# The order of tile pairs at the head of a row-chunked graph layer: three chunks alternating for four pairs, smaller x groups, halved first pairs

**Trace summary.** How to read it: one execution, slowest core, us unless ns; L and a number is a source line. 1 busy time by engine, 2 the same in 40 slices (tenths; PEclk the granted TensorE clock), 3 DMA queues, 4 the chain that set the end, 5 groups by cost and what they waited for, 6 DMA issues and landing times.

```text
span 556.9 us, 7178 instructions; the slowest of 8 cores (553.4 to 556.9 us)
## 1 busy us (share of the span) xinstructions
PE 547.0 (98%) x2486; PEld 436.2 (78%) x2486; DVE 407.4 (73%) x773; ACT 346.8 (62%) x512; POOL 188.7 (34%) x175
## 2 busy tenths in 40 slices
PE   8799999999999999999999999999999999999997
PEld 4588878888888888888888888888866665889876
DVE  5565749977778888868786786667559878635897
ACT  3677568866766757756764864454336766728763
POOL 2576669211006042001123210521202341415784
PEclk9999999999999999999999999999999999999999
DMA  8888898899784988994999788895049800950000
GB/s 225 284 293 260 217 329 265 272 309 288 232 258 114 315 272 253 296 317 159 308 291 297 239 280 271 265 259 182 0 151 315 289 1 1 242 212 1 1 1 20
DMA packets 37317, 119.55 MB, mean 215 GB/s; under 512 B 4000, under 2 KB 4768, under 8 KB 37152
## 3 DMA queue, kind: packets, MB, share of 16 engines
q1 hardware_dynamic: 37280, 119.08, 68.6%
HBM read 102.03 MB, written 17.04 MB: 214 GB/s over the span
## 4 chain that ended last, share of the span: by engine, by line
PE 77%; DVE 8%; ACT 5%; DMA 4%; POOL 3%; issue 3%; SPq 1%; DVEq 0%; ACTq 0%; POOLq 0%
PE bank L1333 21%; PE bank L1335 21%; PE bank L1334 20%; PE bank L1517 5%; PE bank L1416 4%; PE bank L1383 3%; DMA VM<-x_dram 2%; DMA raw<-adj_tiles_dram 2%; ACT hT L596 2%; DVE alo L890 1%; DVE hfull L1253 1%; ACT ahi L605 1%; PE bank L1373 1%; POOL rs_y L435 1%; DVE hlo L1261 1%
## 5 line engine op out<-in xcount | busy, mean ns | idle before, releaser
L890 DVE TENSOR_TENSOR alo<-raw,ahi 128x1024 fp32r<-128x1024 f32 x127 | 170.9, 1354 | 96.6 <-ACT ahi L605 96.1
L1333 PE MATMUL bank<-ahi,xhi 128*128 128x512 f32 x512 | 202.2, 395 | 4.3 <-DVE alo L890 3.2
L605 ACT ACTIVATE ahi<-raw 128x1024 fp32r<-128x1024 f32 x127 | 133.4, 1056 | 114.5 <-PE bank L1335 103.5
L1334 PE MATMUL bank<-alo,xhi 128*128 128x512 f32 x512 | 199.5, 390 | 0.0
L1335 PE MATMUL bank<-ahi,xlo 128*128 128x512 f32 x512 | 199.3, 389 | 0.0
L1333 PEld LDWEIGHTS bank<-ahi,xhi 128*128 128x128 f32 x512 | 96.1, 188 | 27.4 <-DVE alo L890 5.4
L1335 PEld LDWEIGHTS bank<-ahi,xlo 128*128 128x128 f32 x512 | 96.1, 188 | 20.5
L1334 PEld LDWEIGHTS bank<-alo,xhi 128*128 128x128 f32 x512 | 96.2, 188 | 20.3 <-issue 0.7
L491 POOL TENSOR_SCALAR rs_v<-mv 128x4 f32<-128x4 f32 x7 | 4.2, 607 | 148.0 <-DVE mv L940 148.0
L515 POOL TENSOR_TENSOR phi<-stage,cp 128x512 fp32r<-128x512 f32 x16 | 22.8, 1428 | 87.1 <-DMA stage<-moe_w_dram 87.1
L578 POOL TENSOR_TENSOR hlo<-hfull,hhi 128x512 fp32r<-128x512 f32 (+1 forms) x24 | 31.2, 1324 | 9.7 <-ACT hhi L795 9.7
(11 more groups left out here) (250 smaller groups left out, 812.4 us busy)
## 6 DMA issues: line engine op xcount, KB each, us to landing
raw<-adj_tiles_dram SPq DMA_DIRECT2D x127, 512.0 KB, 6.9
sens<-adj_tiles_dram SPq DMA_DIRECT2D x16, 512.0 KB, 7.5
sens_dram<-sens SPq DMA_DIRECT2D x16, 512.0 KB, 8.6
wt<-sens_dram SPq DMA_DIRECT2D x8, 1024.0 KB, 11.8
stage<-moe_w_dram SPq DMA_DIRECT2D x16, 256.0 KB, 7.1
parts_dram<-phi SPq DMA_DIRECT2D x16, 256.0 KB, 6.7
parts_dram<-plo SPq DMA_DIRECT2D x16, 256.0 KB, 7.5
w1hi<-parts_dram SPq DMA_DIRECT2D x4, 512.0 KB, 21.3
```

What stands on the lines that cost most here:

```text
L605: act.activation(ahi[n % R1][:, :], raw[n % A1][:, :], ACT.Copy).then_inc(hi_ready, 1)
L890: dve.tensor_tensor(alo[n % R1][:, :], raw[n % A1][:, :], ahi[n % R1][:, :].bitcast(f32), ALU.subtract).then_inc(lo_ready, 1)
L1333: pe.matmul(dst, whi, mhi, start=start, stop=False)
L1334: pe.matmul(dst, whi, mlo, start=False, stop=False)
```

**Timings so far.**

- measured time, median of 3 runs: 560.04 us (559.26 to 580.16)
- span of the profiled execution, slowest core: 556.9 us
- spans of the 8 cores: 553.4 to 556.9 us
- busy share: TensorE 98%, VectorE 73%, ScalarE 62%, GpSimd 34%
- granted TensorE clock: 1.000 on every core
- the costliest matmul lines (of a unit): 512 matmuls each, 395, 390 and 389 ns
- idle of TensorE before the first of these lines: 4.3 us, of it 3.2 us until a low part of adj was there

**Computes.**

```python
def _cxin_conv(x, a, eps, W, b):
    ax = a @ x
    h = ax + (1.0 + eps[0]) * ax
    for i in range(3):
        h = relu(h @ W[i].T + b[i])
    return h
x = x + concat(_cxin_conv(layernorm(x), adj, ...), _cxin_conv(x2, adj, ...)) @ Wm.T + bm
x = x + ffn0(layernorm(x))     # router, the top half of the rows through a gelu MLP, D to 4D to D
x = x + where(adj < 1, sensitivity(adj), 0) @ (layernorm(x) @ W + B)
x = x + moe(layernorm(x))      # 8 experts, top 2
```

**Modification.** The first twelve units take pairs 0 to 3 of chunks 0, 1 and 2 in turn, the next sixteen pairs 4 to 11 of chunks 0 and 1, then come the rests of chunks 0, 1 and 2. x and x2 come in groups of 2, 2 and then 4 tiles each (9 groups instead of 6, the semaphores reused after 5), their loads and the work on them are spread over units 0 to 25. The first two units instead of one are split and loaded in halves. Chunk 2 accumulates in banks 4 and 5, and the merges of chunks 1 and 2 (which used bank 4) go to bank 6. The work on chunks 1 to 3 after their sums moves four or more units back. The core of the diff:

```diff
     CT = CW // P
     U1 = 2
     NU1 = T // U1
-    XG = [(0, 4), (4, 8), (8, 12), (12, 16), (16, 24), (24, 32)]
-    XG_OF = [next(i for i, (a, b) in enumerate(XG) if a <= g * CT < b) for g in range(NC)]
+    XG = [(0, U1), (U1, CT)] + [(c * CT, (c + 1) * CT) for c in range(1, NC)]
+    NG, XS = len(XG), 5
+    XG_OF = [next(i for i, (a, b) in enumerate(XG) if a <= p * U1 < b) for p in range(NU1)]
     E = moe_w1_in.shape[1]
     HB = 4
     KEEP = N // 2 - 1
...
         return {NU1 * (g + 1) + positions[s]: (g, s) for g, s in SENS_UNITS}
     COUNT_FROM, COUNT_STEP = 16, 4
     LATE = CT * (NC - 4)
-    FRONT = 3 * NU1 // 4
-    ORDER = [(n % 2, n // 2) for n in range(2 * FRONT)] + [(c, p) for c in range(2) for p in range(FRONT, NU1)]
-    ORDER += [(c, p) for c in range(2, NC) for p in range(NU1)]
+    FRONT3, FRONT = NU1 // 4, 3 * NU1 // 4
+    ORDER = [(n % 3, n // 3) for n in range(3 * FRONT3)] + [(c, p) for p in range(FRONT3, FRONT) for c in range(2)]
+    ORDER += [(c, p) for c in range(2) for p in range(FRONT, NU1)] + [(2, p) for p in range(FRONT3, NU1)]
+    ORDER += [(c, p) for c in range(3, NC) for p in range(NU1)]
     HEAD = 1
-    HALVED = 1
+    HALVED = 2
     WARM = 25
     ENDS = {c + 1: ORDER.index((c, NU1 - 1)) + 1 for c in range(NC)}
-    BASE = {c: {1: ENDS[1], 2: ENDS[2] + 6}.get(c, NU1 * c) for c in range(1, NC)}
+    BASE = {c: {1: ENDS[1], 2: ENDS[2] + 6, 3: ENDS[3] + 4}.get(c, NU1 * c) for c in range(1, NC)}
     LAYERS = {BASE[c] + p: (c, i) for c in range(1, NC) for i, p in enumerate((2, 5, 8))}
     MERGES = {BASE[c] + (11 if c < NC - 1 else 10): c for c in range(1, NC)}
     assert ALL1 == len(ORDER)
...
         MAIN = [(bank[6], bank[7]) if c % 2 == 0 else (bank[0], bank[1]) for c in range(NC)]
+        MAIN[2] = (bank[4], bank[5])
+        def merge_bank(c):
+            return bank[6 if c < 3 else 4]
+        hflat = hT[:, :, :].rearrange("p k c -> p (k c)")
+        def normed(a, b):
+            return hflat[:, a % NU1 * D:((b - 1) % NU1 + 1) * D]
         mhi = [mparts[:, b, :] for b in range(2)]
         mlo = [mparts[:, 2 + b, :] for b in range(2)]
         mergew = [wp1[:, cols["merge"][0] + D * b:cols["merge"][0] + D * (b + 1)] for b in range(2)]
         wp_in, rw_in = sem("wp_loaded"), sem("rows_loaded")
-        x_in_s = [sem(f"x_loaded{i}") for i in range(len(XG))]
-        x2_in_s = [sem(f"x2_loaded{i}") for i in range(len(XG))]
+        x_in_s = [sem(f"x_loaded{i}") for i in range(XS)]
+        x2_in_s = [sem(f"x2_loaded{i}") for i in range(XS)]
         adj_in = [sem(f"adj_in{s}") for s in range(A1)]
...
             LOAD_AT, STORE_AT = sens_at((7, 11, 16)), sens_at((18, 24, 29))
             load_x(0)
             load_x2(0)
-            X_AT, X2_AT = {1: 1, 4: 2, 6: 3, 9: 4, 15: 5}, {3: 1, 5: 2, 7: 3, 10: 4, 17: 5}
+            X_AT = {1: 1, 4: 2, 8: 3, 12: 4, 15: 5, 18: 6, 20: 7, 22: 8}
+            X2_AT = {1: 1, 5: 2, 9: 3, 13: 4, 16: 5, 19: 6, 21: 7, 23: 8}
             for c in range(NC):
                 for p in range(NU1):
                     n = c * NU1 + p
...
                         sp.dma_start(raw[n % A1][:, :], adj_tiles[tile, :, :]).then_inc(adj_in[n % A1], 16)
+                    if n in X_AT:
+                        load_x(X_AT[n])
                     if n in X2_AT:
                         load_x2(X2_AT[n])
-                    if n in X_AT:
-                        load_x(X_AT[n])
-                    if n == 21:
+                    if n == 24:
                         sp.dma_start(rw[:, :], rows_in[0, :].partition_broadcast(P)).then_inc(rw_in, 16)
-                    if n == 22:
+                    if n == 24:
                         sp.dma_start(wp1[:, :], wpack_in[:, 0:first_cols]).then_inc(wp_in, 16)
...
             def x2_low(g):
-                s = slice(g * CT, (g + 1) * CT)
+                s = slice(*XG[g])
                 pool.wait_ge(x2hi_r, g + 1)
                 if g == 1:
                     pool.wait_ge(x2lo_r, 1)
                 pool.tensor_tensor(xlo[1][:, s, :], VM[:, s, :], xhi[1][:, s, :].bitcast(f32), ALU.subtract).then_inc(x2lo_r, 1)
             def x1_low(g):
-                s = slice(g * CT, (g + 1) * CT)
-                pool.wait_ge(x1n_r, CT * (g + 1))
+                a, b = XG[g]
+                s = slice(a, b)
+                pool.wait_ge(x1n_r, b)
                 pool.wait_ge(x1hi_r, g + 1)
                 if g == 1:
                     pool.wait_ge(x1lo_r, 1)
-                pool.tensor_tensor(xlo[0][:, s, :], hT[:, g % 4, :].rearrange("p (t d) -> p t d", t=CT),
+                pool.tensor_tensor(xlo[0][:, s, :], normed(a, b).rearrange("p (t d) -> p t d", t=b - a),
                                    xhi[0][:, s, :].bitcast(f32), ALU.subtract).then_inc(x1lo_r, 1)
             x_scale(0)
-            for g in range(1, 5):
+            for g in range(1, NG):
                 x_scale(g)
-                x2_low(g)
-                x1_low(g)
-            x2_low(5)
-            x_scale(5)
-            x1_low(5)
-            for g in range(6, NC):
                 x2_low(g)
...
             def x2_high(g):
-                act.wait_ge(x2_in_s[XG_OF[g]], 16)
-                s = slice(g * CT, (g + 1) * CT)
+                act.wait_ge(x2_in_s[g % XS], 16 * (g // XS + 1))
+                s = slice(*XG[g])
                 act.activation(xhi[1][:, s, :], VM[:, s, :], ACT.Copy).then_inc(x2hi_r, 1)
             def x1_high(g):
-                act.wait_ge(nmr1_ready, XG_OF[g] + 1)
-                if g >= 4:
+                a, b = XG[g]
+                if g:
+                    act.wait_ge(nmr1_ready, g + 1)
+                if g >= 5:
                     act.wait_ge(x1lo_r, g - 3)
-                for k in range(CT if g else 0):
-                    t = g * CT + k
-                    act.activation(hT[:, g % 4, k * D:(k + 1) * D], XU[:, t, :], ACT.Identity, bias=nmr[:, t:t + 1],
+                for t in range(a, b) if g else ():
+                    act.activation(normed(t, t + 1), XU[:, t, :], ACT.Identity, bias=nmr[:, t:t + 1],
                                    scale=rs_y[:, t:t + 1]).then_inc(x1n_r, 1)
-                act.wait_ge(x1n_r, CT * (g + 1))
-                act.activation(xhi[0][:, g * CT:(g + 1) * CT, :], hT[:, g % 4, :], ACT.Copy).then_inc(x1hi_r, 1)
+                act.wait_ge(x1n_r, b)
+                act.activation(xhi[0][:, a:b, :], normed(a, b), ACT.Copy).then_inc(x1hi_r, 1)
...
-            X2_HIGH_AT, X1_HIGH_AT = {2: 1, 5: 2, 8: 3, 12: 4, 14: 5}, {3: 1, 7: 2, 10: 3, 13: 4, 15: 5}
-            LATE_HIGH_AT = {21: 6, 23: 7}
+            X2_HIGH_AT = {1: 1, 6: 2, 10: 3, 14: 4, 17: 5, 20: 6, 22: 7, 24: 8}
+            X1_HIGH_AT = {2: 1, 6: 2, 11: 3, 15: 4, 18: 5, 21: 6, 23: 7, 25: 8}
             x2_high(0)
-            for n in range(HALVED):
+            hi_start(0)
+            x1_high(0)
+            hi_rest(0)
+            for n in range(1, HALVED):
                 hi_start(n)
                 hi_rest(n)
-            x1_high(0)
-            for n in range(NU1):
-                if n >= HALVED:
-                    hi(n)
-                if n in X2_HIGH_AT:
-                    x2_high(X2_HIGH_AT[n])
-                if n in X1_HIGH_AT:
-                    x1_high(X1_HIGH_AT[n])
-            for c in range(1, NC):
+            for c in range(NC):
                 first_pass(c)
...
-            def lo_halves(n):
+            def lo_start(n):
                 dve.wait_ge(half_hi, n + 1)
                 dve.tensor_tensor(alo[n][:, 0:CW], raw[n][:, 0:CW], ahi[n][:, 0:CW].bitcast(f32), ALU.subtract).then_inc(half_lo, 1)
+            def lo_rest(n):
                 dve.wait_ge(hi_ready, n + 1)
                 dve.tensor_tensor(alo[n][:, CW:], raw[n][:, CW:], ahi[n][:, CW:].bitcast(f32), ALU.subtract).then_inc(lo_ready, 1)
-                if n == 0:
-                    dve.wait_ge(x1n_r, CT)
-                    dve.wait_ge(x1hi_r, 1)
-                    dve.tensor_tensor(xlo[0][:, 0:CT, :], hT[:, 0, :].rearrange("p (t d) -> p t d", t=CT),
-                                      xhi[0][:, 0:CT, :].bitcast(f32), ALU.subtract).then_inc(x1lo_r, 1)
             def x_stats(i):
                 a, b = XG[i]
-                dve.wait_ge(x_in_s[i], 16)
+                dve.wait_ge(x_in_s[i % XS], 16 * (i // XS + 1))
                 for t in range(a, b):
...
-            X_STATS_AT = {1: 1, 4: 2, 7: 3, 9: 4}
+            X_STATS_AT = {1: 1, 4: 2, 9: 3, 13: 4, 16: 5, 19: 6, 21: 7, 23: 8}
             x_stats(0)
             dve.wait_ge(x2hi_r, 1)
-            dve.tensor_tensor(xlo[1][:, 0:CT, :], VM[:, 0:CT, :], xhi[1][:, 0:CT, :].bitcast(f32), ALU.subtract).then_inc(x2lo_r, 1)
+            dve.tensor_tensor(xlo[1][:, 0:U1, :], VM[:, 0:U1, :], xhi[1][:, 0:U1, :].bitcast(f32), ALU.subtract).then_inc(x2lo_r, 1)
             dve.wait_ge(rs1_ready, 1)
-            for t in range(CT):
```

(57 more changed lines are left out.)

**Estimate beforehand.** The prediction took TensorE to be fed late in the first 25 us and full afterwards. Minus 3.0 us for the earlier head and plus 0.8 us given back made minus 2.2 us: 557.8 us, range 555.9 to 559.9 us.

**Outcome.** The kernel now needs 2.7% more time.

The changed kernel takes 574.64 us (median of 4 runs, 573.68 to 575.84); the kernel before takes 560.29 us (median of 4 runs, 559.26 to 580.16). The ratio is 1.0271 (95% interval 1.0254 to 1.0288): 2.7% slower, where 0.4% faster was forecast. The profiled execution has a span of 573.9 us on its slowest core, core 5. The other cores have 566.3 to 573.2 us, and all lose time in the same two places: between 60 and 100 us TensorE is idle for 2.2 to 6.5 us (at most 0.33 us before), and near 190 us for 5.3 to 7.7 us (nothing before).

What follows compares the result with a forecast made beforehand.

Steps and rivals of the forecast that it cites:

- the later sums, merges and banks fall beside a full TensorE and cost nothing: After the head, work on sums, merges and banks moved later was taken to run beside a full TensorE, at no cost.
- 0.8 us: Loss allowed near 28 us, where unit 6 wants the group of tiles 4 to 7, whose chain starts only near 20 us.
- a stronger case at units 3, 6 and 7: First groups' norm chains hold ScalarE in program order; these units each wait 1.5 us or more, about 562 us; no separate chance.
- The head: First 25 us: fewer bytes at the queue's front start the first matmul 0.9 us earlier and shrink gaps, minus 3.0 us.
- a gap closed early reaches the end: TensorE is full after the first 25 us, so time won there, out of 4.2 us of gaps, shortens the whole kernel.

**Why the prediction was wrong.**

**What made it slower.** The main cause is a store that holds up the loads. GpSimd splits the expert weights of the last layer into high and low parts beside the units, and SyncE stores these parts to memory. The change moves the layers of finished chunks four units back and leaves those stores where they were. SyncE issues all loads and stores in one order and reached such a store 19.5 us before GpSimd had split the weights, since GpSimd first waited for the statistics of a finished chunk, now four units later. No tile of adj was asked for meanwhile, the tiles in flight ran out, and TensorE stood idle 5.3 to 7.7 us, according to the core, with 2.6 us more at half clock behind it on the slowest. With these stores alone put four units later the kernel took 565.74 instead of 574.64 us; with the layers of two finished chunks alone delayed in the kernel before it took 567.20 instead of 559.47 us. The second cause is ScalarE's order at 60 to 100 us: x comes in nine groups instead of six, the last three only two units (5.5 us) apart with a GpSimd chain of 7.4 to 8.2 us each, and ScalarE, on the slowest core 14.8 us in five waits for such chains, brought the next units' high parts late (5.1 us of idle TensorE on the slowest core between 60 and 100 us, 2.2 to 6.5 us on all). With its work for the last three groups put later, and nothing else, the kernel took 568.05 us, 6.6 us less. Both edits together gave 559.35 us, the time of the kernel before.

**The step that failed: "the later sums, merges and banks fall beside a full TensorE and cost nothing".** Directly they cost little: with all of them in place and the two orders mended the kernel took 559.35 us, and the one wait that shows is 0.45 us for VectorE's low part of a delayed layer. But their dates bind GpSimd and through it SyncE, which feeds TensorE. The sum had 0 us in this place; putting the stores later alone won 8.9 us. The sign of this was in the trace before: SyncE already waited 9.9 us in front of that store. It was a wait of an engine that was off the critical path, hidden by the tiles in five buffers, by estimate 13.7 us of work at 2.73 us each. The stalls bear this out: 19.5 us of waiting left TensorE idle for 5.3 to 7.7 us, and 17.0 us in the kernel before with delayed layers left it idle for 3.0 to 6.0 us, so 11 to 14 us were covered. The shift by four units, 10.9 us, was more than the 4 us that were left.

**The chain of the groups of x.** The forecast feared that ScalarE would be held in program order by norm chains and put 0.8 us on it, at the groups of the first pairs near 28 us, with a stronger case at units 3, 6 and 7 as the way to a slower kernel. The mechanism was the right one and the place was not: TensorE was full from 20 to 60 us (at most 0.05 us idle on any core), so nothing was lost where the 0.8 us was put, and units 6 and 7 had no such wait. TensorE lost its time between 60 and 100 us, at the last three groups, for which the sum had no term; their order on ScalarE cost 6.6 us. The Trainium skill says in "PSUM — Partial Sum Buffer", section "Engine vs sequencer instructions", that the queues of ScalarE, VectorE and GpSimd are strict first-in first-out; the trace agrees, with the high part of adj that came at 86.85 us behind a norm that had waited 3.58 us for GpSimd.

**The head.** The first matmul of the units was forecast for 8.4 us and units 2 and 3 for 15.3 and 18.8 us. It began at 8.63 us, and unit 2 at 16.51 us on the slowest core, where it had been 9.27 and 16.61; the other cores had at most one idle time of 0.45 to 1.25 us there. Between 8 and 30 us TensorE was idle for 0.85 to 4.0 us in the kernel before, 2.35 us in the mean of the eight cores, and for 0.04 to 2.5 us, 0.9 us in the mean, in the changed one. So the head became better by some 1.5 us in the mean, not 3, and the slowest core had nothing of it: 2.49 us idle, and behind its 1.88 us before unit 2 a clock of 0.75 over 15 to 20 and 0.91 over 20 to 25 us, by estimate 1.7 us more, against 4.0 us idle on the slowest core before. The forecast also took it that a gap closed early reaches the end. With the two faults mended none of it is left in the time: the mean idle time between 8 and 30 us is then 1.06 instead of 2.35 us, but 1.06 instead of 0.12 us between 60 and 100 us, and 0.45 us instead of none near 185 us, which is a balance of 0.1 us. Whether the loads that were pushed out of the first 25 us cause these remaining waits was not tried, and the traces leave it open: ScalarE waited 0.9 to 6.3 us for tiles of adj between 60 and 100 us in the mended kernel, but 0.7 to 7.5 us in the kernel before.

**The range** of 555.9 to 559.9 us had no room for a new stall, and a chance of 1% for slower by over 2% was far too little.

**What to carry to other kernels.**

When units are reordered or dated back, go through every in-order queue, the one that only issues loads too, and ask at each wait on it how many units lie between the producer's new date and the wait; a wait that is harmless in the profile has already used part of a margin, here 9.9 of about 13.7 us, and only the rest is free. Count a chain of several engines against the units between two of its calls, at the tightest spacing and not at the first. A date table and the tables that depend on it should move together.

**What the runs showed of the hardware.**

- A stall costs more than its idle time. After 7.65 us of idle TensorE the granted clock was at 1.2 GHz until about 205 us, and matmuls started 0.43 instead of 0.228 us apart, 2.6 us on top of the stall. After the idle 3.30 us before 89.21 us the clock was 0.87 over 90 to 100 us. In the kernel before, idle times of 0.4 to 1.6 us in the head left it at 1.00; on core 5 of the changed kernel one of 1.88 us was followed by 0.75 over 15 to 20 us. Yet one of 2.13 us (core 2 with both faults mended) and one of 2.70 us (core 0 of the kernel before with delayed layers) left it at 1.00, so the length of one idle time does not tell what follows.
- A GpSimd operation with a constant on 128x4 elements (`TENSOR_SCALAR`) took 0.23 us when VectorE was quiet and 1.05 to 1.24 us beside VectorE's subtractions of two SBUF tensors of 128x1024. With the power that follows them (`L450`; the same operation took 1.04 us beside an idle VectorE too, `L502` at 185.29 us), the scale of a group of four tiles took 2.1 to 4.5 us. From the timeline of the changed kernel, where VectorE is idle at 44.55 us and subtracts from 44.78 us on (`L449` took 0.23 us at 21.36 us, beside an idle VectorE):

```profile
44.55 0.23 POOL L448 TENSOR_SCALAR rs_v<-mv 128x4 f32<-128x4 f32 x1 [3.50 <-DVE mv L916]
44.78 1.23 DVE L899 TENSOR_TENSOR alo<-raw,ahi 128x1024 fp32r<-128x1024 f32 x1 [0.32 <-ACT ahi L617]
44.86 1.24 POOL L449 TENSOR_SCALAR nmr<-mv 128x4 f32<-128x4 f32 x1
```

  The Trainium skill, "SBUF — State Buffer", section "SBUF: two separate sides", says that a VectorE operation with two SBUF inputs and a GpSimd operation that reads SBUF take a shared pair of ports in turn, whole instruction by whole instruction. The trace agrees: the small operation ends at 46.10 us, 0.09 us behind the subtraction.
- In the kernel before, the span of a core goes with its idle time in the head: 3.6 to 4.0 us idle between 8 and 30 us on cores 0, 5 and 7, which took 556.4 to 556.9 us, and 0.85 to 1.2 us on cores 1, 4 and 6, which took 553.4 to 554.2 us.
